# Squares for a variance, stored tile by tile instead of token by token

## The edit

ScalarE reads the centred values in the order of the tokens, as before, and stores the square of token 8q + t at place 128t + q, so that a tile of weights is 128 adjacent values; the matmul that loads it takes it as a whole.

```diff
             def deviations(n):
                 if there(n):
                     act.wait_ge(S["cent"], n + 1)
-                    act.activation(ysq[:, n % 2, :], ps_c[:, :], ACT.Square).then_inc(S["sq"], 1)
+                    act.activation(ysq[:, n % 2, :].rearrange("p (t q) -> p q t", t=UT), ps_c[:, :].rearrange("p (q t) -> p q t", t=UT),
+                                   ACT.Square).then_inc(S["sq"], 1)
...
             def variances(n):
                 if there(n):
                     pe.wait_ge(S["sq"], n + 1)
-                    tokens = ysq[:, n % 2, :].rearrange("p (q t) -> p q t", t=UT)
                     for t in range(UT):
-                        last = pe.matmul(ps_st[:, t:t + 1], tokens[:, :, t], k["mean"][:, 0:1],
+                        last = pe.matmul(ps_st[:, t:t + 1], ysq[:, n % 2, t * P:(t + 1) * P], k["mean"][:, 0:1],
                                          start=True, stop=True)
                     last.then_inc(S["stat"], 1)
```

## The program it belongs to

```python
def _block(x, cw, cb, lg, lb, W1, B1, gw, gb, W2, B2):
    h = depthwise_conv7(x, cw) + cb
    mu = mean(h, axis=-1); var = mean(square(h - mu), axis=-1)   # over the 128 channels
    h = (h - mu) * rsqrt(var + eps) * lg + lb
    h = gelu(h @ W1 + B1)            # 128 -> 256
    h = grn(h, gw, gb)               # scales by norms over a sequence
    return x + h @ W2 + B2           # 256 -> 128
for i in range(4):
    x = _block(x, ...[i])
```

## Where the time went without the edit

| | before |
|---|---|
| time, median of 3 runs | 1856.39 us (1853.41 to 1860.21) |
| the profiled execution's own time / its span | 1854.25 / 1852.5 us |
| mean granted TensorE clock | 0.866 |
| PE busy, over the whole span | 1466.9 us (79%) |
| PE weight loads busy | 1058.5 us (57%) |
| VectorE busy | 1080.4 us (58%) |
| ScalarE busy | 757.4 us (41%) |
| variances (L458): matmuls, weight loads | 120.3 us, 126.2 us |
| squares (L343), 32 of them | 32.2 us |

### One profiled run, no edit

The page is one execution under the profiler, slowest core; times in us unless marked ns, Lnnn a source line. Parts: engine busy times, 40 slices in busy tenths (PEclk is TensorE's granted clock), DMA queues, the critical chain, the costliest instruction groups (busy, mean ns, idle before and its releaser), DMA issues. The chain is left out here.

```text
span 1852.5 us, 21965 instructions
## 1 busy us (share of the span) xinstructions
PE 1466.9 (79%) x7148; PEld 1058.5 (57%) x7148; DVE 1080.4 (58%) x2344; ACT 757.4 (41%) x1509; POOL 869.5 (47%) x685
## 2 busy tenths in 40 slices
PE   3799999999995999486579984577875139999993
PEld 2567777676663454354556663576775117777772
DVE  4887777777634897588823332588887403333331
ACT  0265555555544776231523321344533113333331
POOL 6754444444442222100058885000654737778877
PEclk9878888888887898598689997898988559999997
DMA  7721111111100121493045544010311125554432
GB/s 64 71 53 35 36 37 36 36 37 35 35 23 1 34 57 46 89 175 50 12 100 97 90 87 76 9 35 26 92 45 44 65 78 84 83 79 71 72 51 24
DMA packets 178463, 105.09 MB, mean 57 GB/s; under 512 B 50853, under 2 KB 166850, under 8 KB 178370
## 3 DMA queue, kind: packets, MB, share of 16 engines
q1 hardware_dynamic: 137922, 74.17, 16.7%
q0 software_dynamic: 40448, 29.78, 13.4%
HBM read 58.60 MB, written 48.12 MB: 58 GB/s over the span
## 5 line engine op out<-in xcount | busy, mean ns | idle before, releaser
L2315 POOL DMA_INDIRECT out_dram<-mo_yo,mo_ids x160 | 250.2, 1564 | 93.8 <-issue 54.7
L256 DVE SCALAR_TENSOR_TENSOR cnx_y<-top_hT,tok_cw,cnx_y 128x1012 f32<-128x1012 f32 (+2 forms) x192 | 257.4, 1380 | 27.9 <-ACT cnx_y L337 23.0
L1834 POOL DMA_INDIRECT table<-att_rows,att_sloti x128 | 128.1, 1001 | 221.7 <-DVE att_rows L2047 183.9
L2330 ACT ACTIVATE mo_hs<-mo_psh,mo_b 128x512 f32<-128x512 f32 x160 | 109.9, 687 | 187.8 <-PE mo_psh L2382 187.8
L471 PE MATMUL cnx_psw<-cnx_yn,tok_w 128*128 128x512 f32 x256 | 169.0, 797 | 1.7 <-ACT cnx_gl L360 1.7
L2382 PE MATMUL mo_psh<-mo_xT,mo_w 128*128 128x512 f32 x320 | 147.5, 604 | 8.3 <-issue 3.5
L2393 PE MATMUL mo_pso<-mo_w,mo_hs 128*128 128x128 f32 x1280 | 149.6, 275 | 1.2 <-DVE mo_yo L2350 1.2
L2393 PEld LDWEIGHTS mo_pso<-mo_w,mo_hs 128*128 128x128 f32 x1280 | 146.2, 192 | 1.9 <-DVE mo_yo L2350 1.4
L1464 POOL DMA_INDIRECT moe_xg<-xrows,top_idx x64 | 62.0, 968 | 173.6 <-POOLq L42 150.6
L458 PEld LDWEIGHTS cnx_psst<-top_mean,cnx_ysq 128*128 128x128 f32 x512 | 126.2, 332 | 18.1 <-ACT cnx_ysq L343 8.4
L411 POOL TENSOR_TENSOR cnx_rs<-cnx_st,top_nhalf 128x8 f32<-128x8 f32 x32 | 52.6, 1644 | 177.6 <-ACT cnx_st L348 177.6
(11 more groups left out here) (399 smaller groups left out, 2980.0 us busy)
## 6 DMA issues: line engine op xcount, KB each, us to landing
cnx_inv<-inv SPq DMA_DIRECT2D x32, 512.0 KB, 3.7
table<-sel_empty SPq DMA_DIRECT2D x8, 1370.0 KB, 23.8
mo_xg<-table SPq DMA_DIRECT2D x40, 274.0 KB, 3.1
moe_w<-L_ffn_w_dram SPq DMA_DIRECT2D x32, 256.0 KB
ybuf<-lru_ho SPq DMA_DIRECT2D x8, 512.0 KB, 3.2
xrows<-lru_x SPq DMA_DIRECT2D x8, 512.0 KB, 3.3
att_h<-ybuf SPq DMA_DIRECT2D x8, 512.0 KB, 5.1
out_dram<-att_h SPq DMA_DIRECT2D x8, 512.0 KB, 3.2
```

Of the source, the lines that this page charges most:

```text
L256: last = dve.scalar_tensor_tensor(dst[:, :, a:b], src[:, :, a + o:b + o], w["cw"][:, n // NU, t:t + 1], dst[:, :, a:b], ALU.mult, ALU.add)
L1834: pool.indirect_dma_start(table, bass.IndirectOffsetOnAxis(ap=sloti[:, m % 2, q, t:t + 1], axis=0), rows_out[:, m % 2, t, :], None).then_i ...
L2315: pool.indirect_dma_start(out, bass.IndirectOffsetOnAxis(ap=ids[:, i, t:t + 1], axis=0), yo[:, p.u, t, :], None, bounds_check=T - 1, oob_i ...
L2330: act.activation(hs[:, p.u, m, :], psh[:, m, :], ACT.Gelu, bias=b1[:, p.e, m:m + 1])\
```

## A guess before measuring

TensorE was taken to pace the token stage; quicker variance loads save about 2.1 us of a 14.47 us unit, leaving about 12.3, so 31 x 2.15 = 67 us less gives 1790 us, range 1765 to 1820.

## Measured

New time over old: 0.959, so faster.

| | before | after |
|---|---|---|
| time, median of 4 runs each | 1857.35 us | 1780.97 us (1776.58 to 1784.85) |
| ratio, 95% interval | | 0.959 (0.9556 to 0.9623) |
| the profiled execution's own time / span | 1854.25 / 1852.5 us | 1784.15 / 1782.4 us |
| mean granted TensorE clock | 0.866 | 0.878 |

A forecast was written before the change was run, and what follows sets the result against it.

The forecast's parts named there:

- the 16 loads of a unit: TensorE's weight loads for the variances: 4.07 us per unit down to about 1.9, so 2.1 us less.
- ScalarE's store with the stride: Square takes 1.0 us, ends about 2.5 us before the variances are due; even twice that stays hidden.
- VectorE's floor: VectorE's unit without idle 2.23 us before reciprocal and 0.93 us before taps: 14.47 - 3.16 = 11.3 us.
- the clock falls to half during the variances: Second widening takes 3.76 us against the first's 1.88; some of these 1.9 us may return, little counted on.
- the 12.3 of the prediction: Token stage, paced by TensorE: a unit takes about 12.3 us after the change, from 14.47.
- the forecast of 1790 us: Whole kernel: expected time 1790 us, range 1765 to 1820; chance of being faster 0.92.
- The predicted gain: Token stage: 31 x 2.15 = 67 us less.
- case for 1765 us: If the clock stays up, the floor of VectorE gives about 1765 us for the kernel.
- The way to the other side: Clock falls earlier, stays half through narrow matmuls (3.6 us, then twice that); about 1900 us; slower has chance 0.04.

## Afterwards

### Why the prediction was right, and where its parts were off

The main cause: TensorE bounded the stage, busy in the whole of 200 to 400 us, and its stretch of variances fell from 4.07 to 1.86 us per unit of 1,024 tokens. With that its granted clock rose from 0.85 to 0.92, and the second widening (the half of the matmuls from 128 to 256 channels that comes behind the variances) was quicker too, 2.7 us in the mean from 200 to 400 us where it was 3.5. With the loads of whole tiles alone, the store put back, the kernel took 1779.07 us, the time of the full change; with the store alone it took 1862.88, slightly over the 1857.35 of the kernel before; with half as many strided loads 1783.9; and with the quick loads done twice the gain was gone, 1868.51. So the gain is TensorE's time on the variances, with the clock that hangs on it, and nothing else of the change.

*The prediction said that the 16 loads of a unit go from 4.07 to about 1.9 us.* Right: 1.86 us, 65.1 us in all where it was 126.2.

*It said that ScalarE's store with the stride would be hidden even at twice its time.* Nearly right: the square did double, 1.00 to 1.95 us. In the kernel before, the store alone cost some 5 us. After the change no slack was left (in the unit of the timeline after it ends at 332.96 us, and the loads start at 333.01), and TensorE's loads wait 24.6 us for it in all, but with the store put back the waits fell to 9.8 us and the time stayed, because VectorE sets the pace.

*It put VectorE's floor, its unit without the two waits of 2.23 and 0.93 us, at 11.3 us.* This term was mis-sized; the floor is 12.3, and it is what bounds the kernel now. Two things were wrong. The idle time of a steady unit was taken off the mean unit of the stage, 14.47 us, which holds the faster first units; the unit whose idle times were read was 360.24 - 345.41 = 14.83 us long, and 14.83 - 3.16 = 11.7. And a tap, one of VectorE's six instructions of the convolution, takes 2.05 us instead of 1.27 where it runs beside GpSimd's multiply of the second weights. The pairs of these multiplies, one before (its taps start at 360.24 us) and one after (its taps start at 328.79 us):

```profile
358.25 2.94 POOL L419 TENSOR_TENSOR cnx_w2s<-tok_w,cnx_gs 128x512 f32<-128x512 f32 x2
```

```profile
327.83 3.91 POOL L420 TENSOR_TENSOR cnx_w2s<-tok_w,cnx_gs 128x512 f32<-128x512 f32 x2 [1.91 <-DVE cnx_gs L279]
```

Before, GpSimd got on during the wait of 0.93 us ahead of the taps, and its pair ran 0.95 us into them: one tap of a unit was caught. Without that wait it runs 2.95 us into them and two are caught, 0.8 us more (8.31 to 9.11 us for the six). 11.7 + 0.8 = 12.5 is close to the 12.29 measured. With the multiply cut to a sliver no tap was held up, and the kernel took 1764.99 us.

*It said that the clock falls to half during the variances, and counted on little of it coming back.* The fall comes at the end of the variances: before, their loads end at 356.04 us, and the granted clock (behind the busy times of PE, PEld, VectorE, ScalarE and GpSimd) is

```profile
354.00:356.00 2.00, 2.00 (x10) 2.00 (x10) 1.08 (x1) 0.00 (x0) 0.00 (x0) 0.97 0.00 0
356.00:358.00 2.00, 2.00 (x7) 1.48 (x8) 0.53 (x4) 1.17 (x5) 1.49 (x1) 0.50 0.00 0
```

What came back was mis-sized too. From 200 to 400 us the granted clock rose from 0.85 to 0.92. The second widening, at half the clock (1.2 GHz) in all or most of its time before, 3.3 to 3.8 us in each of those units, takes 2.0 us in 7 of the 17 units whose second widening begins between 200 and 400 us now, and 2.7 to 3.7 in the others. TensorE's own unit came to about 11.4 us, as the kernel with the multiply cut to a sliver shows, where TensorE has no gap, and not to the 12.3 of the prediction.

So the 12.3 us per unit that the forecast of 1790 us went by is the unit that was measured, but as VectorE's, not as TensorE's: TensorE gained more than was said, and VectorE's floor took back the difference. That the two errors met at the same unit is luck. The predicted gain was 67 us, the measured one 76 us, and 70 in the profiled executions. The prediction's case for 1765 us, that the clock stays up and VectorE is the bound, is what happened in kind, though the clock stays up in a part of the units alone and the floor was 1 us too low; by that floor the sum is 31 x 3.16 = 98 us less, so 1759 and not 1765. The way to the other side, a clock that stays at half through the narrow matmuls (256 to 128 channels), didn't happen: these took 381 ns in the mean before and 385 after. That the clock can undo the gain is shown by the kernel with the quick loads done twice, where it was 0.84.

### What to carry to other kernels

Weights that were loaded with a stride cost TensorE at every load here (one in 0.246 us, and one in 0.116 where they were adjacent), and the engine that stores them can often take the stride while it waits anyway; look at who has the slack before moving it. When one engine is relieved, work out the next engine's floor from the same unit that its idle times were read in, and ask which of its instructions were quick only because a wait kept them apart from another engine. A stretch of one-column matmuls can be dearer than its own time, through the clock of what follows: here 1.8 us more of it made the unit 2.5 us longer.

### What the runs showed of the hardware that was not expected

The strides: a load of 128x128 float32 weights took 332 ns where the columns lie 32 bytes apart and 192 where they are adjacent, and ScalarE's store of 128x1024 float32 took 1.95 us with a step of 512 bytes and 1.00 with none. The Trainium skill's page "SBUF — State Buffer" (section "Door 1: The DMA port swizzle", its note on cachelines) says that an access that crosses to a new line of 16 bytes pays a penalty, so that float32 can stride over 4 elements for free; both measurements, with steps of 8 and 128 elements, agree with that.

VectorE and GpSimd took turns. The timeline after, in narrow windows, shows single instructions, a tap, the second of GpSimd's two multiplies, and the next tap:

```profile
341.08 2.05 DVE L256 SCALAR_TENSOR_TENSOR cnx_y<-top_hT,tok_cw,cnx_y 128x1012 f32<-128x1012 f32 x1
...
342.03 2.01 POOL L420 TENSOR_TENSOR cnx_w2s<-tok_w,cnx_gs 128x512 f32<-128x512 f32 x1
...
343.06 2.05 DVE L256 SCALAR_TENSOR_TENSOR cnx_y<-top_hT,tok_cw,cnx_y 128x1020 f32<-128x1020 f32 x1
```

A tap alone takes 1.27 us and a multiply alone 1.04; here they are 0.78 and 0.97 us longer, and each ends about a microsecond after the one before it on the other engine, as if it had waited for that one's end. The same page of the Trainium skill (section "Who interferes with whom") says that a VectorE instruction with two inputs in SBUF contends with a GpSimd instruction that reads SBUF, and that such contention is an exclusive lock; the taps have two such inputs, and the times agree.

The granted clock fell while TensorE was without a gap: with the quick loads of the variances done twice it was busy in the whole of 200 to 400 us, and the clock was 0.84 in the mean. One of these falls, behind the one-column matmuls that ran from 315.16 to 318.79 us:

```profile
317.00:319.00 2.00, 2.00 (x21) 2.00 (x20) 0.85 (x1) 0.17 (x1) 0.00 (x0) 1.00 0.00 0
319.00:321.00 2.00, 2.00 (x6) 0.97 (x6) 1.27 (x5) 1.74 (x9) 1.83 (x2) 0.54 0.00 0
```

With a stretch of about 2 us the mean clock of the same time was 0.92 where the loads were quick (1.86 us) and 0.94 where they were half as many and slow (2.17 us).
